# Stores on another engine's queue and value products in batches of four steps, in the small attentions of a hybrid network

### What does this kernel compute?

```python
q = jnp.einsum('btc,hcd->bhtd', x, Wq) + bq[None, :, None, :]
k = jnp.einsum('btc,hcd->bhtd', x, Wk) + bk[None, :, None, :]
v = jnp.einsum('btc,hcd->bhtd', x, Wv) + bv[None, :, None, :]
scores = jnp.einsum('bhtd,bhsd->bhts', q, k) * scale
causal = jnp.triu(jnp.full((Tn, Tn), neg, dtype=scores.dtype), k=1)
probs = jax.nn.softmax(scores + causal, axis=-1)
y = jnp.einsum('bhts,bhsd->bhtd', probs, v)
y = y.transpose(0, 2, 1, 3).reshape(Bn, Tn, H * D)
return y @ Wo + bo
```

### What was edited?

In the projections of mha and mqa, the stores of the first units' parts move from SyncE to the end of ScalarE's program, with a wait for each part there. In the attention stage, the stores of the remaining parts move from the start of SyncE's program to the start of ScalarE's. The ring `e` gets 8 tiles in place of 4. In `order`, every other batch of value products is left out and joined to the next, so that a batch holds four steps (two in the first and the last batch); within it, the waits are taken for two steps at a time.

```diff
@@ small_projections, SyncE @@
-                for n in range(1 if kind == "mqa" else 2):
-                    for j in range(3):
-                        parts_of.store(sp, units[n][0], units[n][1], j, stored)
@@ small_projections, ScalarE @@
                     for n in pair:
                         part_1(n)
+                for n in range(1 if kind == "mqa" else 2):
+                    for j in range(3):
+                        wait_part(act, n, j)
+                        parts_of.store(act, units[n][0], units[n][1], j, stored)
@@ small_attention_stage @@
-    pairs, ring, e_ring, ahead = H // 2, 3, 4, 2
+    pairs, ring, e_ring, ahead = H // 2, 3, 8, 2
...
-        order.append(("values", (g, g + 1)))
+        if g // ahead % 2 == 0:
+            order.append(("values", tuple(range(max(g - ahead, 0), g + ahead))))
+        elif g + ahead == N:
+            order.append(("values", (g, g + 1)))
@@ values, TensorE @@
                 for g in items:
-                    if g in diagonals:
-                        pe.wait_ge(masked.sem, masked.at(masks_up_to(g)))
-                    else:
-                        pe.wait_ge(e_ready.sem, e_ready.at(g + 1))
-                    if g in half_starts and half_starts[g] in copied_before:
-                        pe.wait_ge(copied.sem, copied.at(copied_before[half_starts[g]]))
-                for g in items:
+                    if g % ahead == 0:
+                        for both in (g, g + 1):
+                            if both in diagonals:
+                                pe.wait_ge(masked.sem, masked.at(masks_up_to(both)))
+                            else:
+                                pe.wait_ge(e_ready.sem, e_ready.at(both + 1))
+                            if both in half_starts and half_starts[both] in copied_before:
+                                pe.wait_ge(copied.sem, copied.at(copied_before[half_starts[both]]))
                     pair, n = stream[g]
@@ attention stage, ScalarE, ahead of its loop @@
+            for side, c in late:
+                for j in range(3):
+                    parts_of.store(act, side, c, j, late_stored)
@@ attention stage, SyncE @@
             if kind != "mla":
-                for side, c in late:
-                    for j in range(3):
-                        parts_of.store(sp, side, c, j, late_stored)
                 sp.wait_ge(parts_stored.sem, parts_stored.at(48 * (1 if kind == "mqa" else 2)))
```

### Where does the old version spend its time?

How to read it: one execution, slowest core, us unless ns; L and a number is a source line. 1 busy time by engine, 2 the same in 40 slices (tenths; PEclk the granted TensorE clock), 3 DMA queues, 4 the chain that set the end, 5 groups by cost and what they waited for, 6 DMA issues and landing times. The chain is left out here.

```text
span 2716.9 us, 36833 instructions
## 1 busy us (share of the span) xinstructions
PE 2486.5 (92%) x12374; PEld 1547.2 (57%) x12374; DVE 1517.4 (56%) x3985; ACT 1045.8 (38%) x2058; POOL 741.1 (27%) x1046
## 2 busy tenths in 40 slices
PE   6999899889899999899969988999999999988999
PEld 3235677544788885677732342355666666753355
DVE  5857333476566667433358548645535363547744
ACT  2563122222444443222225724721445363633721
POOL 2223677500000001577612332300112120231300
PEclk8999999999999999999988998999999999988999
DMA  4321675610000001355531122111000000013101
GB/s 135 103 71 58 179 206 162 193 47 27 17 13 13 13 13 51 93 164 164 170 115 41 19 81 67 35 28 45 27 9 18 8 18 8 1 58 81 42 24 45
DMA packets 98985, 180.79 MB, mean 67 GB/s; under 512 B 27825, under 2 KB 52929, under 8 KB 98171
## 3 DMA queue, kind: packets, MB, share of 16 engines
q1 hardware_dynamic: 76634, 121.09, 15.2%
q0 software_dynamic: 18432, 44.11, 5.6%
q10 hardware_dynamic: 3744, 13.37, 1.3%
HBM read 132.38 MB, written 52.43 MB: 68 GB/s over the span
## 5 line engine op out<-in xcount | busy, mean ns | idle before, releaser
L983 ACT ACTIVATE e<-ps 128x1024 f32<-128x1024 f32 (+3 forms) x384 | 294.3, 809 | 197.1 <-PE ps L888 196.1
L868 PE MATMUL ps<-ks,qs 96*128 96x512 bf16 (+3 forms) x768 | 245.6, 356 | 31.0 <-PEq L108 9.8
L1001 DVE CUSTOM_DVE_ANT_0 ps<-ps,mask 128x128 f32<-128x128 f32 (+3 forms) x512 | 244.7, 507 | 46.3 <-PE ps L868 44.6
L1561 PE MATMUL ps<-expert_w_in,xt 128*128 128x352 f32 x768 | 243.4, 467 | 0.0
L1522 POOL DMA_INDIRECT scratch_expert_out<-y,to_row x192 | 193.3, 1007 | 99.4 <-issue 53.1
L888 PE MATMUL ps<-qs,ks 99*128 99x512 bf16 (+3 forms) x768 | 200.1, 331 | 14.7 <-DMA qs<-neg 8.6
L1198 POOL DMA_INDIRECT rows<-scratch_expert_in,from_row x192 | 186.1, 969 | 78.1 <-issue 44.8
L847 POOL TENSOR_SCALAR_AFFINE_SELECT e<-e 128x256 f32<-128x256 f32 x256 | 104.4, 414 | 357.0 <-ACT e L983 354.8
L868 PEld LDWEIGHTS ps<-ks,qs 96*128 96x128 bf16 x768 | 71.1, 99 | 213.1 <-DVE raw L1001 71.7
L1003 DVE TENSOR_REDUCE raw<-ps 128x1 f32<-128x512 f32 x256 | 176.1, 688 | 27.1 <-PE ps L868 27.1
L907 PE MATMUL ps<-e,v 128*17 128x512 f32 (+3 forms) x1536 | 180.9, 498 | 4.5 <-POOL e L847 2.6
(11 more groups left out here) (292 smaller groups left out, 4685.7 us busy)
## 6 DMA issues: line engine op xcount, KB each, us to landing
expert_w_in<-in_expert_w_in SPq DMA_DIRECT2D x64, 352.0 KB, 4.2
scratch_expert_out<-zero ACTq DMA_DIRECT2D x24, 512.0 KB, 4.7
expert_w_out<-in_expert_w_out SPq DMA_DIRECT2D x64, 176.0 KB
choices<-scratch_expert_out SPq DMA_DIRECT2D x10, 1024.0 KB, 5.6
qs<-scratch_q_parts SPq DMA_DIRECT2D x145, 64.0 KB, 2.2
scratch_q_parts<-q SPq DMA_DIRECT2D x24, 256.0 KB
scratch_k_parts<-k SPq DMA_DIRECT2D x18, 256.0 KB
w<-in_diff_w SPq DMA_DIRECT2D x4, 1027.0 KB, 4.8
```

The costliest lines, as they stand in the source:

```text
L868: nc.tensor.matmul(ps[:, at:at + w], qs[0:ROWS, h * T + i * P:h * T + (i + 1) * P], keys, start=True, stop=True).then_inc(ready.sem, 1)
L983: nc.scalar.activation(e[:, g % e_ring, :, 0:w], k.ps[:, bank:bank + 2, 0:w], ACT.Exp).then_inc(e_ready.sem, 1)
L1001: nc.vector.tensor_tensor_reduce(bank, bank, mask[:, BANK - w:BANK], 1.0, -3.0e38, ALU.add, ALU.max, best).then_inc(freed.sem, 1)
L1561: last = nc.tensor.matmul(k.ps[:, s, 0:2 * F0], xt[:, u, c, s * P:(s + 1) * P], w[:, :, c, :], start=c == 0, stop=c == C - 1)
```

### What were the times without the change?

| | |
|---|---|
| median of 3 runs | 2718.97 us (2716.79 to 2730.37) |
| profiled execution, its own time | 2718.71 us |
| its span in the profile | 2716.9 us |
| mean granted TensorE clock | 0.957 |
| TensorE busy (PE) | 2486.5 us, 92% |
| VectorE busy (DVE) | 1517.4 us, 56% |
| ScalarE busy (ACT) | 1045.8 us, 38% |
| GpSimd busy (POOL) | 741.1 us, 27% |
| TensorE busy, scores of the second pass (L888) | 200.1 us, 768 matmuls |
| TensorE busy, value products (L907) | 180.9 us, 1536 instructions |

### Did it help?

Slower: a run takes 1.0% more time than it did.

The changed kernel takes 2749.92 us (median of 5 runs, 2746.93 to 2755.80), the kernel before 2728.43 us in its runs so far (median of 5, 2716.79 to 2730.37). The ratio is 1.0100 with a 95% interval of 1.0083 to 1.0117: some 27 us slower, where 17 us faster was forecast. The two medians by themselves lie 21 us apart; every ratio in this document is the record's own and can differ from the quotient of two medians by some 0.002. The profiled execution took 2747.72 us, with a span of 2746.0 us.

The account below looks back on a forecast made before the run. TensorE was taken to set the pace, with the first attention's start waiting on SyncE's DMA queue. Stores save 13 us; values save 18 less 10 and 4, leaving 4: 17 us faster, 2702 us, range 2686 to 2718.

Parts of the forecast that it names:

- the stores: First attention's maxima about 7 us sooner, some 3 us from less low clock, multi-query attention 3 us: 13 us in sum.
- The middle: In the steady part of the attentions, maxima pieces fill the time while scores wait for exponentials; no loss counted there.
- The gain of a joint batch: 0.20 us saved at each change between scores and values; batches fall from 48 to 25 per attention: 18 us at most.
- The exponentials: In the last third, pieces run out and four steps of scores are held by exponentials: 10 us taken back.
- strongest way to the other side: Some 96 four-step groups each wait half an exponential (0.4 us): 39 us lost against 31 gained, near 2730 us; slower 0.09.
- The end: Where a batch holds a half's end and the next half's start, TensorE waits for ScalarE's copy: 4 us taken back.

### Why was the prediction wrong: three places where a joint batch stops another engine?

The main cause is the joint batches of value products, in three places; the stores have no part in the loss. With the stores moved and the values left in batches of two steps (pairs) the kernel took 0.9989 of the time before (0.9973 to 1.0005), with both parts 1.0100 (1.0083 to 1.0117). Of the 30 us between them, runs that took the joining back place by place put some 13 us on the middle, some 10 us on the end and some 7 us on the start of the four attentions, each uncertain by 6 to 7 us (an estimate from the intervals). The larger ring of exponentials and the regrouped waits were not run by themselves; with both in place, pairs at both ends and a lighter VectorE, nothing was lost (0.9901 against 0.9907).

A step is one block of keys for one pair of heads; a joint batch holds the value products of four steps. A piece is a score product of the first pass, up to 128x512, whose row maxima VectorE takes. A half is the 512 queries of a pair of heads whose products are summed in one PSUM bank, from which ScalarE copies them when the half ends. The middle is the stretch from an attention's first value products to its last piece.

**The middle: VectorE runs dry.** This is the step of the prediction that failed: it said that in the steady part pieces for the maxima fill the time between scores, and put the loss there at nothing. It saw only exponentials as a limit and didn't ask what a batch of 1.9 us does to VectorE, which works on those pieces. VectorE was busy 78 of the middle's 92 us before and gets its pieces over three PSUM banks. In the first attention after the change, VectorE (DVE) and TensorE on the timeline:

```profile
153.93 0.39 PE L872 MATMUL ps<-ks,qs 96*128 96x512 bf16 x1 [0.36 <-DVE raw L1009]
...
156.00 1.91 PE L912 MATMUL ps<-e,v 128*17 128x512 f32 x16
156.09 0.55 DVE L1009 CUSTOM_DVE_ANT_0 ps<-ps,mask 128x384 f32<-128x384 f32 x1
156.56 0.68 DVE L1011 TENSOR_REDUCE raw<-ps 128x1 f32<-128x512 f32 x1
157.85 0.39 PE L872 MATMUL ps<-ks,qs 96*128 96x512 bf16 x1
...
158.27 0.70 DVE L1009 CUSTOM_DVE_ANT_0 ps<-ps,mask 128x512 f32<-128x512 f32 x1 [1.02 <-PE ps L872]
```

VectorE had two pieces left when the batch began, and idled 1.02 us before the next. The pieces that stand close together on the other side of a batch find TensorE waiting for VectorE (0.36 us at 153.93). Waits of the first latent attention's middle (total us, times, longest), TensorE's first and then VectorE's, after:

```profile
PE ps L872 <- DVE raw L1009: 4.1, 12, 0.4
...
DVE ps L1009 <- PE ps L872: 9.4, 12, 2.7
DVE raw L1011 <- PE ps L872: 8.2, 6, 2.6
```

and before:

```profile
PE ps L868 <- DVE raw L1003: 0.8, 2, 0.5
...
DVE ps L1001 <- PE ps L868: 6.7, 17, 0.9
DVE raw L1003 <- PE ps L868: 6.3, 12, 2.4
```

Each engine now waits for the other in turn. A listing of idle time leaves out a delay that ends while TensorE's matmul before is still finishing. Counted from start to start (what is more than 0.03 us beyond the 0.21 us that 512 columns take at full clock, less for fewer columns), the scores and pieces of this middle start late behind VectorE by 9.6 us with joint batches but for the last six steps, by 3.6 with pairs; behind exponentials by 0.7 and 0 us. With 0.8 us for a copy and 0.6 for the moving of maxima that is 8.1 us more, against some 3.7 saved by 17 joints (0.22 us each, see below): 4.4, where 4.3 were measured (96.01 against 91.75 us). In each of the four attentions it is 9.6 against 3.3 to 3.6 us behind VectorE, and no more than 0.7 behind exponentials with joint batches.

To take work off VectorE, two kernels had it look for a maximum in the last 256 columns of a piece only (58 in place of 77 us busy). There, with both ends of the stream left in pairs, joint batches and pairs take the same time within the noise, 0.9901 and 0.9907 of the kernel before; with the full work, joint batches cost 13 us. Even then nothing is gained: in the first latent attention's middle 3.1 us behind VectorE (0.9 with pairs) and 1.9 behind exponentials (0.4) eat what the joints save. A fourth bank for the pieces was not tried: scores, values and pieces use all eight.

**The gain of a joint batch had the right size, and was eaten.** From a batch of 128-wide and one of 512-wide products the prediction took 0.20 us that doesn't go with the width, saved at each of 92 joints, 18 us at most. In the first attention before the change:

```profile
154.83 0.38 PE L868 MATMUL ps<-ks,qs 96*128 96x512 bf16 x1
155.14 1.05 PE L907 MATMUL ps<-e,v 128*17 128x512 f32 x8
156.12 0.39 PE L868 MATMUL ps<-ks,qs 96*128 96x512 bf16 x1
```

Ahead of the products a 512-wide piece holds TensorE for 0.31 us (154.83 to 155.14), where it is 0.22 us ahead of another piece or score: 0.09 us per change. From the products' start to the next piece it is 0.99 us for eight and, in the joint batch above, 1.85 for sixteen (156.00 to 157.85): 0.13 us per joint. Over twelve steps of the first latent attention (steps 38 to 50) the products take 4.64 us in six batches and 4.25 in three, the same 0.13. Together that is some 0.22 us per joint. Still the total of these twelve steps rises from 14.52 to 14.97 us, with listed idle time of 0.64 and 1.30 us (pairs with the stores moved, against joint batches but for the last six steps).

**The exponentials took back about what was allowed for them.** The prediction took 10 us back in the last third, where the pieces have run out and only exponentials pace the scores. TensorE's listed waits for ScalarE ahead of these scores grew from 5.8 to 15.5 us over the program, 9.7 us more. The stretch from the last piece to the last scores is still 0.4 to 0.5 us shorter in each attention (24.9 against 25.4 us), but only because the products of two steps left it for the end: with the last six steps back in pairs it is 25.41 us, as before the change (25.38). So the exponentials used up there what the joints saved, and no more; they are not where the loss is. The prediction's strongest way to the other side, 39 us lost to them, didn't come about.

**The end was seen and put at a quarter of its size.** The prediction gave 4 us to batches that hold a half's end and the next half's start and wait for ScalarE's copy. The batch of steps 90 to 93 is one, and costs 2.3 us in the multi-query attention, 3.8 in the first and 5.2 in each latent one, 16.4 us in all (the stretch from the last scores to the last values): the products of steps 90 and 91 moved from a hole ahead of the last scores to a place behind them; ScalarE's copy waits for them, and the last two exponentials, that stand behind the copy in ScalarE's order, wait too. In three of the four attentions the batches there also ran at the lower of TensorE's two clock levels for a while. With the last six steps back in pairs this stretch is 2.67 us again, and the kernel takes 1.0064 of the time before (1.0042 to 1.0085) in place of 1.0100.

**The start.** The batch of steps 2 to 5 has the same form: it waits 0.78 us within itself for the copy of the half that ends at step 3, and its first two products no longer fill an earlier hole. With the lighter VectorE, the stretches from the first values to the last piece are 367.5 us in sum with joint batches throughout and 356.1 us with pairs at both ends: 11.4 us, of which a lower clock in two attentions (0.96 against 0.99) is a part. In the two latent attentions, both at 0.99, it is 89.22 against 87.69 us and 89.34 against 90.05. With the full maxima the run with both ends in pairs is some 7 us faster than with the end alone, with intervals that overlap, and the middles in the two traces have the same sum (384.96 and 384.97 us); so beyond the wait of 0.78 us in each attention a loss at the start is not shown, and its size stays open within some 3 to 11 us.

**The stores: right in kind, over-sized.** Moving twelve stores off SyncE's queue was to bring the first attention's maxima 7 us sooner, save 3 us of low clock there and 3 us in the multi-query attention, 13 us. Counted from the start of the projections, the first scores of the first attention came 3.0 us sooner and those of the multi-query attention 1.7 us later; with the stores alone the kernel is 3 us faster, not clear of zero. The step that failed is that stores on ScalarE's queue run beside SyncE's work and cost it nothing: six placements of keys that took SyncE 3.75 us in the trace before take 7.32 us beside the first stores of ScalarE (7.93 with the stores moved alone), and the first pieces wait for them (TensorE idle 6.77 us for `ks`, against 5.37 before). In the multi-query attention three placements take 4.72 in place of 1.86 us. Before, and after:

```profile
36.07 3.75 SPq L374 DMA_DIRECT2D ks<-k  x6
```

```profile
35.99 7.32 SPq L374 DMA_DIRECT2D ks<-k  x6
```

The Trainium skill's page "Trainium Kernel Development and Optimization", in Key Constraints, says that DMAs from the SP, ACT and POOL queues run on the same 16 engines and interleave, so that a second queue saves only the issue time. This trace agrees: 7.32 in place of 3.75 us for the same six DMAs beside the stores.

**The range** of 2686 to 2718 us, and the strongest way to the other side (2730 us, by exponentials), both missed for one reason: on the side of the values the sum looked at TensorE and ScalarE alone, and left out VectorE, whose share in the middle was the largest loss.

### What carries over to other kernels?

Before joining short batches on one engine, look for the engine that is fed between them: if it is nearly as busy as the first (here 78 and 87 of 92 us), a batch should be shorter than the work that waits in its buffers, or the joint saves a switch and costs a stall on either side. Count delays from start to start, too: short ones stand in no listing of idle time. At the first and last joint of a stream, and where an accumulator must be copied out within a batch, follow the other engine's order of work through the wait, and leave those steps apart. A DMA moved to a second queue is issued earlier, but here it nearly doubled the time of the transfers beside it (7.32 in place of 3.75 us); ask which transfer it will now run beside, and whether that one is waited for.

### What did the runs show of the hardware?

TensorE's granted clock fell within a stage after a few short waits (0.9 and 0.3 us just ahead), and a whole batch then paid for it. In the end of the first attention after the change, TensorE was busy 0.61 of 1.5 us from 196.5 to 198.0 us at a clock of 0.91, and the next two windows of 1.5 us are at 0.50:

```profile
195.00:196.50 1.50, 0.92 (x4) 0.11 (x2) 0.00 (x0) 1.50 (x3) 0.41 (x1) 1.00 0.00 0
196.50:198.00 1.50, 0.61 (x4) 0.25 (x4) 0.00 (x0) 1.23 (x2) 0.61 (x2) 0.91 0.25 44
198.00:199.50 1.50, 1.50 (x6) 0.30 (x6) 0.00 (x0) 0.00 (x0) 0.20 (x1) 0.50 0.28 49
199.50:201.00 1.50, 1.50 (x6) 0.16 (x2) 0.00 (x0) 0.00 (x0) 0.00 (x0) 0.50 0.00 0
```

The same batch took 3.38 us there and 1.90 us in the multi-query attention, whose waits ahead of it were the same, at 1.00: the fall is not in every place with the same waits. So some 7 of the 16.4 us that the change added between last scores and last values are clock (what is over the multi-query attention's 2.3 us in the other three). The Trainium skill's page "TensorE: Matmul & The Clock Gate", in "A second HAM failure mode: psum-queue depth-cycling", tells of frequent short idle times between groups of matmuls that send the clock to and fro between its two levels. This trace shows one such fall and return: 1.00 up to 196.5 us, 0.50 from 198.0 to 201.0, and 1.00 again from 202.2 us on.

A change of TensorE between a 512-wide bf16 piece or score and the float32 value products cost 0.09 us ahead of the products and 0.13 us behind them, beyond what the columns took: 0.31 in place of 0.22 us ahead, and 1.85 us for sixteen 512-wide products at a stretch against twice 0.99 for eight.
